# A causal convolution moved from TensorE to VectorE in a pipelined mLSTM and expert kernel

## The edit

The taps are no longer matmuls. ScalarE reads x^T in its PSUM bank, scales it with the last tap and writes it to `conv` in SBUF (`begin_conv`). VectorE adds the three columns that spilled over from the chunk before, clears the spill, and adds the other three taps in three shifted passes a half, reading x^T in the PSUM banks. ScalarE's silu reads the sum from SBUF. TensorE projects q and k one behind the other; the v and gate projection is cut into two pairs of sequences, one right after k is turned, the other after the first scores; the order of ScalarE follows (k and k turned are kept earlier; EARLY, MID and LATE, which say where the groups of exponentials are cut, go from 2, 3, 5 to 1, 2, 4). The heads are normalised in two halves, the first between the sums of the third and the fourth sequence.

```diff
-            tap_diag = mix("tap_diag", [P, KT, TAPS, P])
-            xup = [mix(f"xup{g}", [P, KT, G, TAPS - 1 + L]) for g in range(2)]
+            conv = [mix(f"conv{g}", [P, KT, G, L + TAPS - 1]) for g in range(2)]
...
-        EARLY = 2
-        MID = 3
-        LATE = 5
+        EARLY = 1
+        MID = 2
+        LATE = 4
... TensorE
-            def convolve(st):
-                for k in range(KT):
-                    wait(pe_, xup_kept, KT, st, k + 1)
-                    wait(pe_, carry_saved, 1, st.before, 1)
-                    for tap in range(TAPS):
-                        last = T.matmul(PJ[k][:, :], tap_diag[:, k, tap, :], xup[st.g][:, k, :, tap:tap + L], start=tap == 0, stop=tap == TAPS - 1)
-                    last.then_inc(conv_out, 1)
...
             def turn_k(st):
...
-                        wait(pe_, xm_ready, KT, st.next, j + 1)
+                        wait(pe_, conv_out, KT, st.next, j + 1)
...
                 project_qk(st, wq, 0)
-                if not is_last(st):
-                    convolve(nx)
+                project_qk(st, wk, 2)
                 if pv.exists:
                     turn_h(pv)
-                project_qk(st, wk, 2)
-                if pv.exists:
                     turn_og(pv, False)
                 turn_k(st)
+                if not is_last(st):
+                    project_vg(nx, (0, 1))
                 if pv.exists:
                     project_down(pv, False)
                 score(st, 0)
                 if ppp.exists:
                     rank(ppp)
                 if not is_last(st):
-                    project_vg(nx)
+                    project_vg(nx, (2, 3))
                 score(st, 1)
... VectorE
+            def convolve(st):
+                acc = conv[st.g]
+                wait(dve, conv_begun, KT, st, KT)
+                head = acc[:, :, :, 0:TAPS - 1].rearrange("p k b t -> p (k b) t")
+                tail = acc[:, :, :, L:L + TAPS - 1].rearrange("p k b t -> p (k b) t")
+                V.tensor_tensor(head, head, tail, ALU.add).then_inc(conv_steps, 1)
+                wait(dve, conv_steps, 6, st, 1)
+                V.memset(tail, 0.0).then_inc(conv_steps, 1)
+                for by in range(1, TAPS):
+                    for k in range(KT):
+                        wait(dve, conv_steps, 6, st, 2 if by == 1 else 2 * by - 1 + k)
+                        at = acc[:, k, :, by:by + L]
+                        V.scalar_tensor_tensor(at, PJ[k][:, :].rearrange("p (b t) -> p b t", b=G), taps[:, k, TAPS - 1 - by:TAPS - by], at,
+                                               ALU.mult, ALU.add).then_inc(conv_out if by == TAPS - 1 else conv_steps, 1)
...
-            def normalise(st):
-                wait(dve, out_summed, G, st, G)
+            def normalise(st, half):
+                first, rows = 4 * half, slice(half * GH // 2, (half + 1) * GH // 2)
+                two = slice(2 * half, 2 * half + 2)
+                wait(dve, out_summed, G, st, 2 * half + 2)
...
             def slot(st):
...
+                if not is_last(st):
+                    convolve(nx)
                 if pv.exists:
                     gate_output(pv)
-                if not is_last(st):
-                    carry_taps(nx)
                 if ppp.exists:
                     choose(ppp)
+                if not is_last(st):
+                    bias_gates(nx, (0, 1))
                 if pv.exists:
                     add_residual(pv)
                 weigh_scores(st, range(0, 4))
                 if ppp.exists:
                     place_rows(ppp)
                 if not is_last(st):
-                    bias_gates(nx, range(G))
+                    bias_gates(nx, (2, 3))
...
                 sum_heads(st, 2)
+                normalise(st, 0)
                 if pp.exists:
                     find_top(pp)
                 if not is_last(st):
                     keep_factors(nx)
                 sum_heads(st, 3)
-                normalise(st)
+                normalise(st, 1)
...
-            for k in range(KT):
-                for tap in range(TAPS):
-                    last = V.tensor_scalar(tap_diag[:, k, tap, :], ident[:, :], taps[:, k, tap:tap + 1], None, ALU.mult)
-            last.then_inc(diag_ready, 1)
... ScalarE
-                    wait(act, carry_saved, 1, st.before, 1)
-                    A.activation(xup[st.g][:, k, :, TAPS - 1:], src, ACT.Copy).then_inc(xup_kept, 1)
+                    wait(act, xm_ready, KT, st.before, k + 1)
+                    A.activation(conv[st.g][:, k, :, 0:L], src, ACT.Copy, scale=taps[:, k, TAPS - 1:TAPS]).then_inc(conv_begun, 1)
...
-                    A.activation(xm[st.g][:, k, :], PJ[k][:, :], ACT.Silu, bias=convb[:, k:k + 1]).then_inc(xm_ready, 1)
+                    A.activation(xm[st.g][:, k, :].rearrange("p (b t) -> p b t", b=G), conv[st.g][:, k, :, 0:L], ACT.Silu, bias=convb[:, k:k + 1]).then_inc(xm_ready, 1)
...
                 if not is_last(st):
-                    keep_x(nx)
+                    begin_conv(nx)
                 keep_q(st)
+                keep_k(st)
...
                     A.preload_act_table_set("silu_and_others")
                     silu_x(nx)
                     A.preload_act_table_set("natural_log_exp_and_others")
-                keep_k(st)
+                keep_k_tm(st)
                 exp_weights(st, range(EARLY if started else 0, MID))
-                keep_k_tm(st)
+                if not is_last(st):
+                    keep_v(nx, (0, 1))
                 exp_weights(st, range(MID, LATE))
                 if not is_last(st):
-                    keep_v(nx)
+                    keep_v(nx, (2, 3))
                     exp_gates(nx)
```

More of the change, by code:

```diff
@@ L322, in build @@
         xup_T = sem("xup_T")
-        xup_kept = sem("xup_kept")
-        diag_ready = sem("diag_ready")
+        conv_begun = sem("conv_begun")
+        conv_steps = sem("conv_steps")
         conv_out = sem("conv_out")
-        carry_saved = sem("carry_saved")
         xm_ready = sem("xm_ready")
@@ L645, in turn_h @@
             def turn_h(st):
-                wait(pe_, h_normed, 1, st, 1)
+                wait(pe_, h_normed, 2, st, 2)
                 for k in range(KT):
@@ L670, in turn_k, with project_vg @@
                     last.then_inc(k_T, 1)
-            def project_vg(st):
+            def project_vg(st, batches):
                 wait(pe_, xm_ready, KT, st, KT)
-                for b in range(G):
+                for b in batches:
                     if b < 2:
@@ L835, in _ @@
             first = Step(0, 0)
-            pe_.wait_ge(diag_ready, 1)
             turn_x(first)
-            convolve(first)
-            project_vg(first)
+            project_vg(first, range(G))
             turn_gates(first)
@@ L1013, in sum_heads @@
                 else:
-                    wait(dve, h_normed, 1, st.prev, 1)
+                    wait(dve, h_normed, 2, st.prev, 2)
                 V.tensor_tensor(inter[:, :, :], i[:, 0:NH * E1].rearrange("p (h e) -> p h e", h=NH),
@@ L1029, in sum_heads @@
                 last.then_inc(state_kept, 1)
-            def normalise(st):
-                wait(dve, out_summed, G, st, G)
[L1033 to L1041, removed]
+            def normalise(st, half):
+                first, rows = 4 * half, slice(half * GH // 2, (half + 1) * GH // 2)
+                two = slice(2 * half, 2 * half + 2)
+                wait(dve, out_summed, G, st, 2 * half + 2)
+                dot = osum[:, two, :, DH].rearrange("p b h -> p (b h)")
+                V.scalar_tensor_tensor(den[:, 0, rows], dot, -1.0, dot, ALU.mult, ALU.max).then_inc(den_steps, 1)
+                wait(dve, den_steps, 8, st, first + 1)
+                V.tensor_tensor(den[:, 1, rows], den[:, 0, rows], cols[st.g][:, 2, rows], ALU.max).then_inc(den_steps, 1)
+                wait(dve, den_steps, 8, st, first + 2)
+                V.tensor_scalar(den[:, 2, rows], den[:, 1, rows], GATE_EPS, None, ALU.add).then_inc(den_steps, 1)
+                wait(dve, den_steps, 8, st, first + 3)
+                V.reciprocal(den[:, 3, rows], den[:, 2, rows]).then_inc(den_steps, 1)
+                wait(dve, den_steps, 8, st, first + 4)
                 wait(dve, h_T, KT, st.prev, KT)
-                V.tensor_tensor(h_tm[:, :, :].rearrange("p b (h e) -> p (b h) e", h=NH), osum[:, :, :, 0:DH].rearrange("p b h e -> p (b h) e"),
-                                den[:, 3, :].unsqueeze(2).broadcast_to([P, GH, DH]), ALU.mult).then_inc(h_normed, 1)
+                V.tensor_tensor(h_tm[:, two, :].rearrange("p b (h e) -> p (b h) e", h=NH), osum[:, two, :, 0:DH].rearrange("p b h e -> p (b h) e"),
+                                den[:, 3, rows].unsqueeze(2).broadcast_to([P, GH // 2, DH]), ALU.mult).then_inc(h_normed, 1)
             def row_moments(st):
@@ L1172, in _ @@
             for g in range(2):
-                V.memset(xup[g][:, :, :, 0:TAPS - 1], 0.0)
```

(19 more changed lines are left out.)

## The computation

```python
x_up = x @ W_up.T                                   # D = 128 -> 2 * INNER = 512
x_mlstm, x_og = jnp.split(x_up, 2, axis=-1)
xc = x_mlstm.transpose(0, 2, 1)
y = lax.conv_general_dilated(xc, conv_w[:, None, :], (1,), [(KCONV - 1, 0)],   # KCONV = 4, one filter a channel
                             dimension_numbers=('NCH', 'OIH', 'NCH'), feature_group_count=INNER)
x_mlstm = jax.nn.silu((y + conv_b[None, :, None]).transpose(0, 2, 1))
q = (x_mlstm @ Wq.T).reshape(b, s, NH, DH).transpose(0, 2, 1, 3)               # NH = 8, DH = 32; k and v alike
i_pre = (x_mlstm @ W_ig.T + b_ig).transpose(0, 2, 1)                           # and f_pre: the gates
h = _mlstm_chunkwise(q, k, v, vecI, vecF, L, DH ** (-0.5), EPS)
    # in it: h = num / (jnp.maximum(jnp.abs(den_l), jnp.exp(-m_comb)) + eps)
h = h.transpose(0, 2, 1, 3).reshape(b, s, INNER)
h = h + skip * x_mlstm
h = h * jax.nn.silu(x_og)
return h @ W_down.T
```

## Baseline

| what | value |
|---|---|
| time, median of 3 | 2057.27 us (2056.43 to 2057.82) |
| the profiled execution's own time | 2059.12 us, span 2057.3 us |
| PE (matmul) busy | 1680.7 us, 82% |
| DVE (VectorE) busy | 1121.6 us, 55% |
| ACT (ScalarE) busy | 862.1 us, 42% |
| POOL (GpSimd) busy | 1077.1 us, 52% |
| one step, 817.34 to 861.80 us | 44.46 us: PE 41.60, DVE 27.78, ACT 21.51, POOL 26.12 busy |
| granted TensorE clock, 400 to 1400 us | 1.00 of full speed |

### Profiler output for the unedited kernel

How to read it: one execution, slowest core, us unless ns; L and a number is a source line. 1 busy time by engine, 2 the same in 40 slices (tenths; PEclk the granted TensorE clock), 3 DMA queues, 4 the chain that set the end, 5 groups by cost and what they waited for, 6 DMA issues and landing times. The chain is left out here.

```text
span 2057.3 us, 37261 instructions
## 1 busy us (share of the span) xinstructions
PE 1680.7 (82%) x10851; PEld 1247.4 (61%) x10851; DVE 1121.6 (55%) x3764; ACT 862.1 (42%) x2126; POOL 1077.1 (52%) x1009
## 2 busy tenths in 40 slices
PE   2799999999999999999999999999639998886000
PEld 1477677776677776677776677776527776664000
DVE  4156566676566666566666566766553333444222
ACT  1444454544454444554444555444215554443000
POOL 1333466555666556666556666556450004777776
PEclk8899999999999999999999999999759999999555
DMA  3423232233232233222232232233133445665343
GB/s 92 145 81 114 73 101 96 94 101 106 84 101 94 91 104 105 87 97 94 93 111 96 90 100 89 92 117 90 47 95 132 134 133 170 210 202 173 99 106 87
DMA packets 128042, 222.49 MB, mean 108 GB/s; under 512 B 20895, under 2 KB 84677, under 8 KB 123845
## 3 DMA queue, kind: packets, MB, share of 16 engines
q1 hardware_dynamic: 85509, 124.45, 18.1%
q0 software_dynamic: 30912, 76.07, 13.4%
q10 hardware_dynamic: 11520, 20.98, 2.6%
HBM read 160.82 MB, written 60.61 MB: 108 GB/s over the span
## 5 line engine op out<-in xcount | busy, mean ns | idle before, releaser
L1657 POOL DMA_INDIRECT expert_rows<-slot_out,slot_idx x256 | 246.9, 965 | 277.4 <-issue 276.8
L1426 ACT ACTIVATE decay<-decay,cols 128x128 f32<-128x128 f32 x1024 | 312.3, 393 | 94.8 <-POOL decay L1586 94.8
L738 PE MATMUL bank<-v,decay 128*128 128x132 f32 x2048 | 285.3, 283 | 52.9 <-DVE decay L982 52.9
L1598 POOL DMA_INDIRECT slot_in<-xn,slot_i x256 | 252.3, 986 | 98.1 <-issue 77.0
L738 PEld LDWEIGHTS bank<-v,decay 128*128 128x128 f32 x2048 | 250.8, 191 | 64.1 <-DVE decay L982 59.0
L1605 POOL TENSOR_TENSOR v_w<-v,cols 128x1056 f32<-128x1056 f32 x32 | 63.5, 1984 | 395.8 <-DVE cols L1005 382.5
L628 PE MATMUL bank<-xup,tap_diag 128*128 128x512 f32 x512 | 227.0, 595 | 0.0
L982 DVE TENSOR_TENSOR decay<-bank,decay 128x512 f32<-128x512 f32 x256 | 165.0, 687 | 41.0 <-ACT decay L1426 32.4
L879 PE MATMUL bank<-tile_xT,w_now 128*128 128x512 f32 x320 | 163.4, 636 | 25.7 <-DVE tile_xT L1271 25.2
L1586 POOL TENSOR_SCALAR_AFFINE_SELECT decay<-decay 128x2048 f32<-128x2048 f32 x64 | 152.2, 2396 | 47.5 <-DMA decay<-stab_dram 47.5
L628 PEld LDWEIGHTS bank<-xup,tap_diag 128*128 128x128 f32 x512 | 97.1, 190 | 124.3 <-issue 124.0
(11 more groups left out here) (188 smaller groups left out, 2932.1 us busy)
## 6 DMA issues: line engine op xcount, KB each, us to landing
decay<-stab_dram SPq DMA_DIRECT2D x32, 2064.0 KB, 8.4
tile_rows<-slot_in SPq DMA_DIRECT2D x80, 256.0 KB
slot_out<-tile_out ACTq DMA_DIRECT2D x80, 256.0 KB
h<-h_sb SPq DMA_DIRECT2D x32, 256.0 KB, 2.3
h_again<-h SPq DMA_DIRECT2D x32, 256.0 KB, 3.3
out<-out_rows SPq DMA_DIRECT2D x32, 256.0 KB, 2.9
slot_in<-xn,slot_i POOLq DMA_INDIRECT x256, 2.2
expert_rows<-slot_out,slot_idx POOLq DMA_INDIRECT x256
```

What stands on the lines that cost most here:

```text
L738: last = T.matmul(o[:, k * HPK * E1:(k + 1) * HPK * E1], decay[st.g][:, b * NH + k * HPK + r, 0:L], v1[st.g][:, b, k, r, :, :].rearrange(" ...
L1426: last = A.activation(e, e, ACT.Exp, bias=cols[st.g][:, 0, b * NH + h:b * NH + h + 1])
L1598: Q.indirect_dma_start(out=slot_in[:, :], out_offset=bass.IndirectOffsetOnAxis(ap=slot_i[st.g][:, j:j + 1], axis=0), in_=xn[st.g][:, j % G ...
L1657: Q.indirect_dma_start(out=expert_rows[st.g][:, j, :], out_offset=None, in_=slot_out[0:rows, :], in_offset=bass.IndirectOffsetOnAxis(ap=sl ...
```

## Forecast, written ahead of the run

No engine alone bounds the 44.4 us step; two handovers to TensorE (last weighted scores, last head sum) do. 2.9 us gained less 1.9 lost is net 1.0 us a step, 30 us over 32 steps: 2028 us, range 2000 to 2058.

## On the chip

New time over old: 1.0393, so slower.

The changed kernel takes 2139.22 us (median of 4, 2136.83 to 2139.62) against 2057.39 us for the kernel before on the same chip: a ratio of 1.0393, 95% interval 1.0378 to 1.0407, or 81.8 us more where 29 less were forecast. The profiled execution took 2136.83 us, its span is 2135.1 us. A step in the middle of the mixer, from one weighting of v to that six steps later, lasts (995.60 - 712.44) / 6 = 47.2 us, where it was 43.95 us before (from the start of one q to the next, 44.01 and 43.89 us by turns; the 44.46 us of the one step in the table ahead reach 0.45 us into the next).

The account below looks back on a forecast made before the run.

Parts of the forecast that it names:

- Seven microseconds a step leave TensorE, VectorE pays 4.7: Mixer step: sixteen tap passes of 0.44 us leave TensorE; VectorE gets six of about 0.72 us and two small ones.
- The projections of v move forward and bring 2.9 us a step, 93 us in all: From q's start, silus end at 12.0 us, projections near 21.1 instead of 25.3; last weighted score about 2.9 us earlier.
- The taps fit into an idle stretch of 7.5 us of VectorE and cost nothing: VectorE's tap work, some 4.7 us a step, falls into its 7.5 us idle before the turned heads came.
- its strongest way to the other side: Taps beside GpSimd's mask stretch like the product of heads (3.0 us, not 1.2), silus 2 us later: about 2075 us.
- The first half of the normalisation costs 1.9 us a step, 61 us: Half the normalisation ahead of the last head sum, where VectorE has no gaps, delays q's start by 1.9 us a step.

## Afterwards

### Why the prediction was wrong

It forecast 2028 us (2000 to 2058), 29 us less than before; measured were 2139.2 us, 81.8 us more. The main cause of the slowdown is the normalisation cut in two, whose first half stands ahead of the last head sum. With the normalisation in one piece and all else as changed, the kernel took 2040.0 us, so the cut costs 99.3 us. The second cause is GpSimd's mask, its two passes over the decay weights, which holds up short VectorE operations ahead of the taps: with the mask held back until they are done, the kernel took 2071.2 us, so the mask costs 68.0 us. With both edits it took 1972.0 us. The four times fit together: 1972.0 + 99 + 68 = 2139. So the forecast missed by 111 us in three places: the mask's hold, 68.0 us, wasn't in the sum; the cut stood in it with 61 us instead of 99.3; and the gain stood in it with 93 us instead of 85.4. (32 steps of a net 1.0 us are 32 us and not 30; that rounding makes up the difference.)

Point by point:

- **Seven microseconds a step leave TensorE, VectorE pays 4.7.** Right. The taps took 0.744 us each and 4.04 us for six, the two small operations ahead of them 0.25 us, and TensorE's tap passes are gone.
- **The projections of v move forward and bring 2.9 us a step, 93 us in all.** It didn't come in the changed kernel. There the silus end 14.3 to 15.4 us after the start of q, where 12.0 was forecast, and TensorE starts the second half of the first attend (scores times v), which needs the last weighted score, 32.0 us after the start of q on average, where it was 30.6 before. It did come once the cut and the mask's hold were both taken away: there the silus end at 11.9 us, the second half of the attend starts at 27.2, and the kernel takes 2057.4 - 1972.0 = 85 us less. The kernel before was not run with the mask held back; with the normalisation cut there, the hold was followed by 4.92 us of idle time of VectorE in the step looked at, so that it cost nothing.
- **The taps fit into an idle stretch of 7.5 us of VectorE and cost nothing.** This step failed. The second half of the normalisation, which stands before them, took 7.0 us, where it takes 2.0 with the mask held back, so they ended 12.1 to 13.3 us after the start of q, and the turning of k and the projection of v waited. Two operations on den, the denominators of the heads, took 1.91 and 1.93 us instead of 0.19, and the half product 2.16 instead of 0.69. In the kernel before, GpSimd waited for the mask's data until 2.2 to 2.6 us after the start of q, and by then these operations were done. The first half of the normalisation puts the factors, and the weighting of v behind them, 1.6 us later; the data were there, and the mask followed at once, 1.3 us after the start of q. The forecast had priced a delay from the mask, as its strongest way to the other side, with 2075 us; but it put the delay on the taps, which weren't touched, and didn't follow when the mask would start.
- **The first half of the normalisation costs 1.9 us a step, 61 us.** This term was mis-sized: measured were 99.3 us in the changed kernel. Put alone into the kernel before, the cut costs 65.7 us, near the 61, but with some luck. The operations themselves take 1.6 us and make TensorE's wait for the head sum 1.4 us longer; another 1.0 us comes from q, which takes 5.40 us and not 3.70 in 13 of 22 steps, at the lower clock. In the changed kernel three differences to the same kernel in one piece can be seen: the wait for the head sum is 1.9 us a step instead of 0.2, q takes 5.40 us in 8 of 21 steps instead of in none, and the silus end 14.75 us after the start of q instead of 13.65, on average. These overlap, and how the 99.3 us divide among them was not tried.
- **TensorE's clock was no term of the sum at all.** This failed too. Before, the clock was 1.00 in the mixer, and TensorE had two waits a step, of up to 1.3 and 1.8 us. After the change the clock is 0.90. In the step shown there are three waits of 2.69, 1.47 and 2.86 us, and behind each a stretch of over 3 us with the clock near its lower level (0.53 to 0.56); a fourth wait, for the taps, is 0.96 us there and up to 2.8 in others. With TensorE kept busy by repeats the clock was 0.99 and the kernel took 2074.2 us, 65.0 less. This doesn't come on top of the other two: it is partly the form in which their waits cost time. Taking off the mask's hold and the clock together gave 116.7 us of the 133.0 that they give singly. In the fastest kernel, normalised in one piece and with the mask held back, the clock is still 0.95.

The Trainium skill, page "SBUF — State Buffer", section "Who interferes with whom", has the rule that sorts these operations. VectorE and GpSimd share a pair of SBUF ports. A VectorE instruction with two SBUF inputs contends for it with a GpSimd instruction that reads SBUF, and so does one in a two-port mode, as `tensor_scalar` can be; the one issued first keeps the pair for its whole length, and the other blocks fully. A VectorE instruction with at most one SBUF input, outside these modes, doesn't contend. The traces agree: den (two SBUF inputs) takes 1.91 us instead of 0.19, its `tensor_scalar` 1.93 instead of 0.18, the sum of the carried columns 1.96 instead of 0.18, but a tap, with one of its inputs in PSUM, 0.744 us beside the mask as without it.

For the clock, the Trainium skill, page "TensorE: Matmul & The Clock Gate", section "HAM oscillation — how this bites in real kernels", tells of a kernel that waits again in every iteration and pays the slow restart in every one. The rows here agree in kind: three such restarts in the step shown, though not in every step (q is slow in 8 of 21).

### What to carry to other kernels

Before a short VectorE operation is put somewhere, look at what GpSimd runs at that moment and where its inputs lie: a 0.2 us operation with both inputs in SBUF cost 1.9 us beside a mask, while the taps that read PSUM weren't touched; and if the change moves what releases GpSimd, its passes move too. Work put ahead of the value on which TensorE waits is paid nearly in full in each iteration, and more where the longer wait brings TensorE's clock down: 1.6 us of operations in each of 32 steps cost 65.7 us, about 2.1 us a step. When a bundle of edits loses, undo the small ones by themselves: here the main part of it, the taps on VectorE with the new order of the projections, took 18 us off with the cut undone, and 85 us with the mask held back as well.

### What the runs showed that was not expected

- The cost of the cut and that of the mask don't mix: 99.3 and 99.2 us for the cut, 68.0 and 68.0 us for the mask, each with and without the other. That they agree so closely may be partly chance, as the operations held differ (7.0 us instead of 2.0 for the second half with the cut, and in one piece 3.0 instead of 1.2 for the product and 1.96 instead of 0.18 for the carried columns), and as the idle time of the next point falls on one of the four kernels alone in its full size.
- In the kernel with the cut and the mask held back, VectorE stood idle for up to 2.6 us before the first operation of the taps in every second step (11 of 23, 26.1 us), while everything it needed was there by the timeline; steps alternate between 42 to 45 and about 46 us. In the changed kernel the same idle time is 8.9 us in ten steps. With the normalisation in one piece and the mask held back it isn't there, and 19 of 23 steps take 40.8 to 40.9 us. Its cause was not tried. The row, from the waits of VectorE in the kernel with the cut and the mask held back, between 400 and 1400 us (us in total, times, longest):

```profile
DVE conv L932 <- issue: 26.1, 11, 2.6
```
